# A three-round graph kernel in which all 4689 row gathers are issued by GpSimd, instead of 4596 by GpSimd and 93 by two other queues

## The chip, the cores and the metric

The kernel runs on one core of one Trainium2 chip. The metric is the device time of one execution in microseconds (us); the span is the time from the first to the last instruction of a profiled execution.

## What is computed

Three rounds of message passing run over one graph of 12,500 nodes and 200,000 edges, every node carrying 128 float32 features. In each round every edge fetches the row of its source node, multiplies it by the edge's weight, and adds it to its destination node. The reference, cut to that:

```python
h = jnp.maximum(_layernorm(x, axis=-1), 0.0)
# two relational layers: round 0 and round 1
for r in range(4):
    m = m + (edge_type == r)[:, None] * (h[src] @ W[r])
out = segment_sum(m * ew[:, None], dst) + h @ root + bias
# relu after the first layer; then x = x + (second layer)
h = jnp.maximum(_layernorm(x, axis=-1), 0.0)
# round 2
agg = segment_sum(edge_weight[:, None] * h[src], dst)
x = x + agg @ W.T + b
```

The edges come sorted by destination.

## The kernel before

**Chunks, groups, units, rounds.** 128 edges are a chunk, four chunks a group, four groups a unit of 16 chunks. There are 1563 chunks, thus 98 units, in each of the three rounds: 4689 chunks in all. The rows of a chunk are 128 rows of 512 bytes, taken from a table in DRAM by node number: `table0` in round 0 (the first 64 chunks come from `x` itself), `table1` in round 1, `table2` in round 2. The tables of rounds 1 and 2 are written by the round before, so a round's first gather waits for the last store of the round before it (`table_ready`, L585).

**Who fetches.** GpSimd (POOL in the profile) gathers a chunk with one indirect DMA (L558) into one of 64 slots of `rows`. It waits for the index list of the unit (`s_idx`), and, from unit 12 on, at the second chunk of each group for TensorE to have begun the group two before it (`paced`, `s_begun`, L574). It skips the chunks for which `is_single` holds. These are chunk 12 (`SK`) of some units: of every fourth unit (`by_sp`: 23 in round 0, 24 in each of rounds 1 and 2) and, in rounds 1 and 2 only, of one further unit in eight (`by_act`: 11 a round). The rows of the first kind are fetched by SyncE (SP), those of the second by ScalarE (ACT), one row with one DMA: `single_rows` (L481) and `act_rows` (L777) load eight row addresses from an SBUF list into registers and issue eight DMAs of 512 bytes with them (L502, L798). A quarter of a chunk is fetched per unit by SP, an eighth by ACT, between their other work. The rows land in `spare` and `spare_a`, two buffers each, and TensorE reads the chunk from there (`chunk_rows`, L281). Four loads at the start (L409, L412) and seven VectorE instructions (L1194 to L1202) prepare the address lists.

**Who uses the rows.** For each chunk TensorE multiplies the gathered rows by a 0/weight matrix that sends edges to destinations (L975 in round 0, 192 columns; L1016 in rounds 1 and 2, 48 columns). In round 0 the four relations' sums of a unit are then mixed with four matmuls (L893), and a node tile is finished (L915 and neighbours). VectorE (DVE) builds the matrices and adds the sums into `acc`; ScalarE copies results out of PSUM; SP stores finished tiles. All orders are written out by hand, engine by engine; no scheduler is involved.

Of the kernel before, what the change touches and what calls it, by code (L numbers as in the profile page):

```python
# [4 lines left out]
P = 128  # L5
CG = 4
UG = 4
UC = CG * UG
RING = 4
# [5 lines left out]
OB = 8  # L15
SE = 4
AE = 8
# [6 lines left out]
def build(nc, x, src, dst, etype, weight, W1, root1, b1, W2, root2, b2, W3, b3, out):  # L24
# [16 lines left out]
    NO = NU // SE  # L41
    AO = NU // AE
# [7 lines left out]
    SK = UC - CG  # L50
# [13 lines left out]
    row_bytes = 4 * D  # L64
    in_bytes = [t.rearrange("n d -> (n d)").unsqueeze(0).bitcast(mybir.dt.uint8) for t in (table0, table1, table2)]
# [3 lines left out]
    with ctx:  # L69
# [19 lines left out]
        spare = sb("spare", [P, 2, D])  # L89
        single_src, single_type = sb("single_src", [NO, P], i32), sb("single_type", [NO, P], i32)  # L90
        spare_a = sb("spare_a", [P, 2, D])
        act_src, act_type = sb("act_src", [AO, P], i32), sb("act_type", [AO, P], i32)
        act_at = [sb(f"act_at{r}", [AO, P], i32) for r in range(2)]
        single_at = [sb(f"single_at{r}", [NO, P], i32) for r in range(3)]

# [65 lines left out]
        s_single = [[sem(f"s_single{r}{b}") for b in range(2)] for r in range(3)]  # L161
        s_single_at = sem("s_single_at")
        s_single_list = sem("s_single_list")
        s_by_act = [sem(f"s_by_act{b}") for b in range(2)]
# [68 lines left out]
        def by_sp(r, u):  # L233

            return u % SE == SE - 1 and (r > 0 or u >= SE)

        def is_single(r, u, k=SK):

            return k == SK and (by_sp(r, u) or by_act(r, u))

        def by_act(r, u):

            return r > 0 and u % AE == 1 and AE < u < AO * AE

        def act_number(r, u):

            return (r - 1) * (AO - 1) + u // AE - 1

        def single_number(r, j):

            return r * NO + j - 1

        def single_buffer(n):

            return spare[:, n % 2, :]

        def single_gathers(r, u):

            units_so_far = [(p, w) for p in range(r + 1) for w in range(u % RING, NU - 1 if p < r else u + 1, RING)]
            return 16 * sum(not is_single(p, w) for p, w in units_so_far)  # L260

        def wait_rows(eng, r, u, k):

            if u == NU - 1:
                eng.wait_ge(s_tail[k], 16 * (r + 1))
            elif is_single(r, u, k) and by_act(r, u):
                n = act_number(r, u)
                eng.wait_ge(s_by_act[n % 2], 16 * P * (n // 2 + 1))
            elif is_single(r, u, k):
                n = single_number(r, u // SE)  # L270
                so_far = len(range(n, single_number(r, 0 if r else 1) - 1, -2))
                eng.wait_ge(s_single[r][n % 2], 16 * P * so_far)
            elif k == SK:
                eng.wait_ge(rows_signal(u, k), single_gathers(r, u))
            elif k % CG < CG - 1:
                v = u % RING
                per_round = NI if v < last_units - 1 else NI - 1
                both = 2 if k % CG == CG - 2 else 1
                eng.wait_ge(s_row[v * UG + k // CG][k % CG], 16 * both * (r * per_round + u // RING + 1))

        def chunk_rows(r, u, k):  # L281

            if is_single(r, u, k) and by_act(r, u):
                return spare_a[:, act_number(r, u) % 2, :]
            if is_single(r, u, k):
                return single_buffer(single_number(r, u // SE))
            return rows[:, u % RING * UC + k, :]
# [65 lines left out]
        def _(eng):  # L353
# [52 lines left out]

            last = NO * SE * UC * P
            for to, arr in ((single_src, src), (single_type, etype)):
                eng.dma_start(to[:, :], arr[0:last].rearrange("(j c e) -> j c e", c=SE * UC, e=P)[:, (SE - 1) * UC + SK, :]  # L409
                              ).then_inc(s_single_list, 16)  # L410
            for to, arr in ((act_src, src), (act_type, etype)):
                eng.dma_start(to[:, :], arr[0:AO * AE * UC * P].rearrange("(j c e) -> j c e", c=AE * UC, e=P)[:, UC + SK, :]  # L412
                              ).then_inc(s_single_list, 16)

# [66 lines left out]
            def single_rows(r, j, lo, hi):  # L481

                n = single_number(r, j)
                if lo == 0:
                    if n == 0:
                        eng.wait_ge(s_single_at, 7)
                    elif n > 1:
                        r0, j0 = divmod(n - 1, NO)
                        u = j0 * SE + SE - 1
                        if r0 == 0:  # L490
                            eng.wait_ge(s_half, 2 * u + 2)
                        else:
                            eng.wait_ge(s_agg, (r0 - 1) * NU + u + 1)
                numbers, table = single_at[r], in_bytes[r]
                to = single_buffer(n).bitcast(mybir.dt.uint8)
                for p in range(lo, hi, OB):
                    found = nc.values_load_multi_w_load_instructions(
                        numbers[j:j + 1, p:p + OB], engines=(mybir.EngineType.SP,), min_val=0,
                        max_val=table.shape[1] - row_bytes,
                        skip_runtime_bounds_check_because="the lists name nodes of the graph alone")[1]  # L500
                    for k in range(OB):
                        eng.dma_start(to[p + k:p + k + 1, :], table[0:1, bass.ds(found[k], row_bytes)]  # L502
                                      ).then_inc(s_single[r][n % 2], 16)

            def singles(r, u):

                if u < 2:
                    if r > 0:
                        single_rows(r, 0, u * P // 2, (u + 1) * P // 2)
                else:  # L510
                    j, part = divmod(u + 2, SE)
                    if 0 < j < NO:
                        single_rows(r, j, part * P // SE, (part + 1) * P // SE)

            for u in range(NU):
                if u % 2 == 0 and 2 <= u < NT - 2:
                    next_h(u - 1)
                if u > 2:
                    table1_out(u - 3)
                    if u % 2 == 0 and u < NT:  # L520
                        next_x(u - 3)
                singles(0, u)
# [4 lines left out]
            for u in range(NU):  # L527
                if u % 2 == 0 and u > 2:
                    table2_out(u - 4)
                singles(1, u)  # L530
# [4 lines left out]
            for u in range(NU):  # L535
                if u % 2 == 0 and u > 2:
                    out_pair(u - 4)
                singles(2, u)
# [8 lines left out]
        def _(eng):  # L547
# [14 lines left out]
            def gather_unit(table, r, i, v):  # L562
# [7 lines left out]
                for k in range(chunks_of(u)):  # L570
# [4 lines left out]
                    if not is_single(r, u, k):  # L575
                        gather(table, v * UC + k, rows_signal(u, k))
# [41 lines left out]
        def _(eng):  # L618
# [158 lines left out]
            def act_rows(r, u):  # L777

                j, part = divmod(u + AE - 1, AE)
                if not 0 < j < AO:  # L780
                    return
                n = act_number(r, j * AE + 1)
                if part == 0:
                    if j == 1:
                        eng.wait_ge(s_single_at, 7)
                        for s in range(2):
                            eng.wait_ge(s_stored[s], stored_by(r, s, 0))
                    if n > 1:
                        r0, j0 = divmod(n - 2, AO - 1)
                        eng.wait_ge(s_agg, r0 * NU + (j0 + 1) * AE + 2)  # L790
                table = in_bytes[r]
                for p in range(part * P // AE, (part + 1) * P // AE, OB):
                    found = nc.values_load_multi_w_load_instructions(
                        act_at[r - 1][j:j + 1, p:p + OB], engines=(mybir.EngineType.Activation,), min_val=0,
                        max_val=table.shape[1] - row_bytes,
                        skip_runtime_bounds_check_because="the lists name nodes of the graph alone")[1]
                    for k in range(OB):
                        eng.dma_start(spare_a[p + k:p + k + 1, n % 2, :].bitcast(mybir.dt.uint8),  # L798
                                      table[0:1, bass.ds(found[k], row_bytes)]).then_inc(s_by_act[n % 2], 16)

            def fast(r):

                def unit(i, v):
# [6 lines left out]
                    act_rows(r, u)  # L810
# [259 lines left out]
        def _(eng):  # L1070
# [122 lines left out]
            eng.wait_ge(s_single_list, 64)  # L1193
            eng.tensor_scalar(single_at[0][:, :], single_src[:, :], float(row_bytes), None, ALU.mult).then_inc(s_single_at, 1)  # L1194
            eng.tensor_scalar(single_at[2][:, :], single_src[:, :], float(2 * row_bytes), None, ALU.mult).then_inc(s_single_at, 1)
# [321 lines left out]
```

## Time and profile before

| | |
|---|---|
| device time, median of 3 runs | 5777.22 us (5776.45 to 5778.41) |
| span of the profiled execution | 5774.9 us |
| GpSimd busy | 4343.6 us (75%) |
| TensorE busy | 3158.5 us (55%) |
| VectorE busy | 1415.7 us (25%) |
| ScalarE busy | 439.1 us (8%) |
| mean busy share of the 16 DMA engines | 0.27 in round 0, 0.23 later |

No device time of the profiled execution itself is given apart from its span; the median of the runs is 2.3 us above that span. Busy time counts only data work: instructions that load registers, wait or issue a DMA on SP or ACT are not in it. For GpSimd's indirect DMAs the busy time is that of writing the descriptors, not that of the transfer. In a list of instructions, the number in square brackets is the idle time ahead of an instruction and what ended it; "issue" means that nothing which the profile shows was waited for.

### The profile page before, as it was taken

Reading aid. Unit: us, or ns where it says so; the run is one execution under the profiler, and the core shown is the slowest. Engines: PE = TensorE matmul, PEld = TensorE weight load, DVE = VectorE, ACT = ScalarE, POOL = GpSimd, SP = SyncE. Lnnn points to the kernel's source line nnn. Section 1 sums busy time; section 2 is a strip of 40 time slices with the busy share of each in tenths; the row PEclk is TensorE's granted clock in tenths of the full one; section 3 lists DMA queues with packets and bytes.
Section 4 is the critical chain, followed back from the end, with each engine's and each line's share of the span. In section 5 each row is a group of like instructions: output and inputs, shape, how many; then the busy total and the mean of one; then the engine's idle time right before and its main releaser. Section 6 shows DMA issues by size and latency. Waiting matters only on the chain.

```text
span 5774.9 us, 61089 instructions
## 1 busy us (share of the span) xinstructions
PE 3158.5 (55%) x11399; PEld 2521.8 (44%) x11399; DVE 1415.7 (25%) x5042; ACT 439.1 (8%) x1183; POOL 4343.6 (75%) x4604
## 2 busy tenths in 40 slices
PE   3766666666666545444444444444444445444454
PEld 2655544544555434333334443434444444444443
DVE  7433333333333222122212222211111111111111
ACT  5111111111111000000000000000000000000000
POOL 7777777777777677777777777777777777777777
PEclk7878788788877655555555555555555555555555
DMA  6222222222222222222222222222222222222222
GB/s 173 82 76 74 73 75 74 73 75 74 73 75 74 61 62 62 61 60 62 62 60 61 62 62 60 62 59 60 62 62 60 62 62 60 62 62 61 60 62 58
DMA packets 285830, 392.59 MB, mean 68 GB/s; under 512 B 92011, under 2 KB 199360, under 8 KB 285440
## 3 DMA queue, kind: packets, MB, share of 16 engines
q0 software_dynamic: 147072, 301.50, 20.0%
q1 hardware_dynamic: 132736, 85.70, 4.9%
q14 instruction: 299, 2.45, 0.1%
q8 instruction: 91, 1.49, 0.1%
q10 hardware_dynamic: 5632, 1.45, 0.1%
HBM read 336.95 MB, written 51.34 MB: 67 GB/s over the span
## 4 chain that ended last, share of the span: by engine, by line
POOL 74%; issue 24%; PE 1%; DMA 1%; DVE 0%; ACT 0%; POOLq 0%; DVEq 0%
POOL rows L558 74%; DMA rows<-table,idx 1%; PE bank L975 0%; PE bank L915 0%; PE bank L893 0%; PE bank L908 0%; PE bank L923 0%; DMA table<-st 0%; DMA table<-sums 0%; DMA st<-in_src_dram 0%; PE bank L924 0%; DVE win L1342 0%; PE bank L1016 0%; DVE acc L1223 0%; POOLq L69 0%
## 5 line engine op out<-in xcount | busy, mean ns | idle before, releaser
L558 POOL DMA_INDIRECT rows<-table,idx x4532 | 4276.9, 944 | 1402.1 <-issue 1378.0
L1016 PE MATMUL bank<-win,rows 128*128 128x48 f32 x6112 | 1816.9, 424 | 1938.7 <-DMA rows<-table,idx 1917.4
L1016 PEld LDWEIGHTS bank<-win,rows 128*128 128x128 f32 x6112 | 1474.6, 317 | 2281.5 <-DMA rows<-table,idx 2261.1
L975 PE MATMUL bank<-win,rows 128*128 128x192 f32 x3080 | 850.0, 404 | 634.9 <-DMA rows<-table,idx 490.2
L975 PEld LDWEIGHTS bank<-win,rows 128*128 128x128 f32 x3080 | 587.4, 226 | 846.9 <-DMA rows<-table,idx 670.2
L1223 DVE TENSOR_TENSOR acc<-acc,bank 128x48 f32 x1173 | 237.8, 203 | 1106.0 <-PE bank L893 956.6
L1342 DVE TENSOR_SCALAR win<-iota,key,sw_col 128x192 f32<-128x192 f32 x1563 | 501.5, 391 | 18.2 <-PE bank L908 16.2
L688 ACT ACTIVATE tile_T<-acc 128x128 f32<-128x128 f32 x196 | 60.4, 309 | 2852.5 <-DVE acc L1223 2852.5
L1285 DVE TENSOR_SCALAR idx<-src_col 128x16 int32<-128x16 int32 x98 | 18.5, 191 | 829.7 <-PE bank L1016 829.7
L893 PE MATMUL bank<-sums,W1s 128*128 128x192 f32 (+1 forms) x784 | 218.7, 445 | 0.4 <-ACT sums L736 0.4
L1372 DVE TENSOR_TENSOR bank<-bank,rel 128x384 f32<-128x384 f32 x392 | 218.6, 558 | 0.7 <-issue 0.2
L1292 DVE SCALAR_TENSOR_TENSOR idx<-src_col,type_col 128x16 int32<-128x16 int32 x98 | 18.5, 191 | 772.1 <-PE bank L1016 772.1
L893 PEld LDWEIGHTS bank<-sums,W1s 128*128 128x128 f32 x784 | 205.1, 280 | 0.9 <-ACT sums L736 0.9
L1273 DVE TENSOR_TENSOR st<-bank,x_rows 128x128 f32<-128x128 f32 x98 | 28.6, 292 | 709.3 <-PE bank L947 709.3
L1094 DVE BATCH_NORM_STATS2 stats<-bank 128x6 f32<-128x128 f32 x98 | 29.2, 299 | 677.9 <-PE bank L945 677.9
L915 PE MATMUL bank<-W2s,tile_T 128*128 128x512 f32 x194 | 147.9, 858 | 0.0
L1376 DVE TENSOR_TENSOR win<-bank,w_col 128x384 f32<-128x384 f32 x196 | 109.0, 556 | 6.8
L1376 DVE TENSOR_TENSOR win<-bank,sw_col 128x384 f32<-128x384 f32 x196 | 109.0, 556 | 6.8
L623 ACT ACTIVATE std<-mv,eps 128x1 f32<-128x1 f32 (+3 forms) x127 | 37.2, 293 | 822.3 <-DVE mv L1100 822.3
L701 ACT ACTIVATE acc<-bank,b2s 128x128 f32<-128x128 f32 x98 | 36.0, 367 | 740.8 <-PE bank L924 740.8
L736 ACT ACTIVATE sums<-bank 128x384 f32<-128x384 f32 x196 | 85.6, 495 | 5.6 <-PE bank L975 5.6
L678 ACT ACTIVATE hT<-bank 128x128 f32<-128x128 f32 x98 | 27.2, 277 | 756.6 <-PE bank L901 756.6
(123 smaller groups left out, 1235.4 us busy)
## 6 DMA issues: line engine op xcount, KB each, us to landing
spare<-table SPq DMA_DIRECT2D x9088, 0.5 KB
rows<-table,idx POOLq DMA_INDIRECT x4532, 2.5
spare_a<-table ACTq DMA_DIRECT2D x2816, 0.5 KB
table<-st SPq DMA_DIRECT2D x146, 256.0 KB, 2.4
x_rows<-table SPq DMA_DIRECT2D x49, 128.0 KB
x_rows<-in_x_dram SPq DMA_DIRECT2D x48, 128.0 KB
h_rows<-table SPq DMA_DIRECT2D x48, 128.0 KB, 2.3
out_dram<-st SPq DMA_DIRECT2D x48, 128.0 KB, 2.1
```

Of the source, the lines that this page charges most:

```text
L558: eng.indirect_dma_start(out=rows[:, slot, :], out_offset=None, in_=table[:, :], in_offset=bass.IndirectOffsetOnAxis(ap=idx[:, slot:slot + ...
L623: eng.activation(std[:, p, 0:n], mv[:, p, 0:n, 1], ACT.Sqrt, bias=eps[:, 0:1]).then_inc(s_std, 1)
L688: eng.activation(tile_T[:, s, :], columns(t), ACT.Copy).then_inc(s_prep, 1)
L736: eng.activation(sums[:, v % 2, 2 * h:2 * h + w, :].rearrange("p g w -> p (g w)"), half_ps[v % 2 * 2 + h][:, 0:w * RW], ACT.Copy).then_inc ...
L893: ins = eng.matmul(mix_ps[:, 0:w], W1s[:, k, :], rhs(k), start=(k == 0), stop=(k == R - 1))
L915: eng.matmul(wide_of(t)[:, :], inner_of(t, s), W2s[:, :, :].rearrange("p r d -> p (r d)"), start=True, stop=True).then_inc(s_fin, 1)
L975: ins = eng.matmul(half_ps[v % 2 * 2 + h][:, q % 2 * RW:(q % 2 + 1) * RW], chunk_rows(0, u, q * CG + k), wide[:, v % 2, q * CG + k, :], st ...
L1016: ins = eng.matmul(agg_of(u, v, q)[:, q * W:(q + 1) * W], chunk_rows(r, u, q * CG + k), window[:, slot, :], start=(k == 0), stop=(k == n - 1))
L1223: eng.tensor_tensor(a, a, sums_ps, ALU.add).then_inc(s_acc, 1)
L1342: ins = eng.tensor_scalar(wide[:, v % 2, q * CG + k, :], iota[:, 0:RW], key0[:, bass.ds(c, 1)], sw_col[:, bass.ds(c, 1)], ALU.is_equal, AL ...
L1372: eng.tensor_tensor(match_ps[:, 0:n, :], iota_ps.unsqueeze(1).to_broadcast([P, n, W]), rel[:, bass.ds(c + lo, n)].unsqueeze(2).to_broadcas ...
L1376: eng.tensor_tensor(slots, match_ps[:, 0:n, :], wt[:, bass.ds(c + lo, n)].unsqueeze(2).to_broadcast([P, n, W]), ALU.mult).then_inc(s_windo ...
```

## The change

SP and ACT fetch no rows any more. The functions that choose, number, issue and await such chunks are removed, with their buffers, lists and semaphores; GpSimd's `if` goes, so that it gathers every chunk into `rows`; TensorE reads every chunk from `rows` and waits on the semaphores of `rows` alone.

```diff
-OB = 8
-SE = 4
-AE = 8
...
-        spare = sb("spare", [P, 2, D])
-        single_src, single_type = sb("single_src", [NO, P], i32), sb("single_type", [NO, P], i32)
-        spare_a = sb("spare_a", [P, 2, D])
...
-        def by_sp(r, u):
-
-            return u % SE == SE - 1 and (r > 0 or u >= SE)
...
-        def by_act(r, u):
-
-            return r > 0 and u % AE == 1 and AE < u < AO * AE
...
             if u == NU - 1:
                 eng.wait_ge(s_tail[k], 16 * (r + 1))
-            elif is_single(r, u, k) and by_act(r, u):
-                n = act_number(r, u)
-                eng.wait_ge(s_by_act[n % 2], 16 * P * (n // 2 + 1))
-            elif is_single(r, u, k):
...
-                eng.wait_ge(s_single[r][n % 2], 16 * P * so_far)
-            elif k == SK:
-                eng.wait_ge(rows_signal(u, k), single_gathers(r, u))
             elif k % CG < CG - 1:
...
                     if paced(r, u, k):
                         eng.wait_ge(s_begun, u * UG + k // CG + (r * NG + 1 - LEAD))
-                    if not is_single(r, u, k):
-                        gather(table, v * UC + k, rows_signal(u, k))
+                    gather(table, v * UC + k, rows_signal(u, k))
...
-            for to, arr in ((single_src, src), (single_type, etype)):
-                eng.dma_start(to[:, :], ...
...
-                singles(0, u)
...
-                    act_rows(r, u)
...
-            eng.wait_ge(s_single_list, 64)
-            eng.tensor_scalar(single_at[0][:, :], single_src[:, :], float(row_bytes), None, ALU.mult).then_inc(s_single_at, 1)
```

Line numbers shift with the removed code: the gather is L558 before and L453 after. On GpSimd's queue nothing changes but the count of the gathers. Before:

```order
L558 DMA rows<-in_x_dram,idx 128x128 x64
L583 TENSOR_LOAD flag
L583 ISA x2
L605 COMPARE_AND_BRANCH
L558 DMA rows<-table,idx 128x128 x4532
```

And after, at the same place:

```order
L453 DMA rows<-in_x_dram,idx 128x128 x64
L477 TENSOR_LOAD flag
L477 ISA x2
L499 COMPARE_AND_BRANCH
L453 DMA rows<-table,idx 128x128 x4625
```

4532 gathers from the tables become 4625: 93 more, which are the 71 chunks of SP and the 22 of ACT.

On SP's queue, early in round 0, `L428` (`L360` after) stores a tile of `table1`, `L388` loads the next tiles, and `L497`/`L502` are the address loads and the row DMAs. Before:

```order
L388 DMA x_rows<-in_x_dram 128x2x128
L497 TENSOR_LOAD single_at
L502 DMA spare<-table 1x512 x8
L497 TENSOR_LOAD single_at
L502 DMA spare<-table 1x512 x8
L497 TENSOR_LOAD single_at
L502 DMA spare<-table 1x512 x8
L497 TENSOR_LOAD single_at
L502 DMA spare<-table 1x512 x8
L428 DMA table<-st 128x512
```

And after:

```order
L328 DMA x_rows<-in_x_dram 128x2x128
L360 DMA table<-st 128x512
L328 DMA h_rows<-table 128x2x128
L360 DMA table<-st 128x512
```

What is left on SP keeps its order; only the row DMAs between are gone.

## Rows read from the trace of the kernel before

**Rows 1.** The page's chain that ended last, shares by engine and line.

```profile
POOL 74%; issue 24%; PE 1%; DMA 1%; DVE 0%; ACT 0%; POOLq 0%; DVEq 0%
```

**Rows 2.** Groups by line, GpSimd: count | busy us, mean ns | idle before, releaser.

```profile
L558 POOL DMA_INDIRECT rows<-table,idx x4532 | 4276.9, 944 | 1402.1 <-issue 1378.0 <-DMA table<-sums 12.0 <-DMA table<-st 8.5
L558 POOL DMA_INDIRECT rows<-in_x_dram,idx x64 | 64.5, 1008 | 20.4 <-issue 19.2 <-DVE idx L1088 1.2
```

**Rows 3.** Timeline, GpSimd: first and last table gather of each round; start, us.

```profile
88.12 0.94 POOL L558 DMA_INDIRECT rows<-table,idx  x1 [0.30 <-issue]
...
1930.67 0.94 POOL L558 DMA_INDIRECT rows<-table,idx  x1 [0.30 <-issue]
1943.57 0.94 POOL L558 DMA_INDIRECT rows<-table,idx  x1 [11.96 <-DMA table<-sums]
...
3850.01 0.94 POOL L558 DMA_INDIRECT rows<-table,idx  x1 [0.30 <-issue]
3859.43 0.94 POOL L558 DMA_INDIRECT rows<-table,idx  x1 [8.47 <-DMA table<-st]
...
5765.93 0.94 POOL L558 DMA_INDIRECT rows<-table,idx  x1 [0.30 <-issue]
```

**Rows 4.** Waits of GpSimd: us in total, times, longest us.

```profile
POOL rows L558 <- PE bank L975: 3.7, 12, 0.3
```

**Rows 5.** Instructions at `spare` and `spare_a`: ns min/median/max, first and last start.

```profile
L502 SPq DMA_DIRECT2D spare<-table x9088: 227/228/440, 97.6 to 5678.1; - x198
L798 ACTq DMA_DIRECT2D spare_a<-table x2816: 213/213/532, 1989.0 to 5608.8; - x188
```

**Rows 6.** Timeline, GpSimd, 48:80, before the first row transfer.

```profile
48.06 0.94 POOL L558 DMA_INDIRECT rows<-in_x_dram,idx  x1 [0.30 <-issue]
...
79.27 0.94 POOL L558 DMA_INDIRECT rows<-in_x_dram,idx  x1 [0.30 <-issue]
```

**Rows 7.** Timeline, GpSimd and SP, 470:485, during row transfers.

```profile
470.36 0.94 POOL L558 DMA_INDIRECT rows<-table,idx  x1 [0.30 <-issue]
470.61 12.84 SPq L502 DMA_DIRECT2D spare<-table  x32
...
482.85 0.94 POOL L558 DMA_INDIRECT rows<-table,idx  x1 [0.30 <-issue]
```

**Rows 8.** Timeline, VectorE and GpSimd, where their instructions meet.

```profile
33.11 1.77 DVE L1144 TENSOR_TENSOR rel<-key_col,base_f 128x1560 f32<-128x1560 f32 x1
33.22 2.49 POOL L558 DMA_INDIRECT rows<-in_x_dram,idx  x1 [0.30 <-issue]
...
71.09 0.42 DVE L1194 TENSOR_SCALAR single_at<-single_src 24x128 int32<-24x128 int32 x1
...
71.78 0.94 POOL L558 DMA_INDIRECT rows<-in_x_dram,idx  x1 [0.30 <-issue]
...
72.28 0.27 DVE L1202 SCALAR_TENSOR_TENSOR single_at<-single_src,single_at 24x128 int32<-24x128 int32 x1
```

**Rows 9.** Windows: busy us of each engine, TensorE's granted clock, DMA share, GB/s.

```profile
330.00:1930.00 1600.00, 1074.77 (x3991) 817.26 (x3992) 515.90 (x1783) 186.36 (x488) 1209.30 (x1282) 0.81 0.27 74
1010.00:1020.00 10.00, 7.95 (x21) 5.55 (x22) 4.49 (x15) 0.00 (x0) 7.56 (x8) 0.52 0.21 54
```

**Rows 10.** Timeline, TensorE, 1010:1020, in a stretch at the lower clock.

```profile
1010.32 3.49 PE L975 MATMUL bank<-win,rows 128*128 128x192 f32 x8 [1.80 <-DMA rows<-table,idx]
1015.45 1.65 PE L975 MATMUL bank<-win,rows 128*128 128x192 f32 x4 [1.64 <-DMA rows<-table,idx]
1016.89 0.63 PE L908 MATMUL bank<-hT,root1s 128*128 128x128 f32 x2
...
1019.87 2.40 PE L975 MATMUL bank<-win,rows 128*128 128x192 f32 x10
```

**Rows 11.** The chain of waits, 236:246: start, us, what.

```profile
239.81 2.57 PE bank L893 x8
```

More of the change, by code:

```diff
@@ L40, in build @@
     NI = -(-NU // RING)
-    NO = NU // SE
-    AO = NU // AE
     last_units = NU - (NI - 1) * RING
@@ L49, in build @@
     RAW = RING * UG
-    SK = UC - CG
     LASTQ = NG - (NU - 1) * UG - 1
@@ L63, in build @@
     table2 = nc.dram_tensor("table2", (NT * P, 2 * D), fp32, kind="Internal").ap()
-    row_bytes = 4 * D
-    in_bytes = [t.rearrange("n d -> (n d)").unsqueeze(0).bitcast(mybir.dt.uint8) for t in (table0, table1, table2)]
     gathered = (table0, table1.rearrange("n (r d) -> (n r) d", d=D), table2.rearrange("n (a d) -> (n a) d", d=D))
@@ L88, in build @@
         rows = sb("rows", [P, NSLOT, D])
-        spare = sb("spare", [P, 2, D])
-        single_src, single_type = sb("single_src", [NO, P], i32), sb("single_type", [NO, P], i32)
-        spare_a = sb("spare_a", [P, 2, D])
-        act_src, act_type = sb("act_src", [AO, P], i32), sb("act_type", [AO, P], i32)
-        act_at = [sb(f"act_at{r}", [AO, P], i32) for r in range(2)]
-        single_at = [sb(f"single_at{r}", [NO, P], i32) for r in range(3)]
         win = sb("win", [P, WIN])
@@ L160, in build @@
         s_begun = sem("s_begun")
[L161 to L164, printed above, removed]
         s_idx_part, s_agg_part = sem("s_idx_part"), sem("s_agg_part")
@@ L231, in rows_signal @@
             return s_tail[k] if u == NU - 1 else s_row[u % RING * UG + k // CG][min(k % CG, CG - 2)]
-        def by_sp(r, u):
-            return u % SE == SE - 1 and (r > 0 or u >= SE)
-        def is_single(r, u, k=SK):
-            return k == SK and (by_sp(r, u) or by_act(r, u))
-        def by_act(r, u):
-            return r > 0 and u % AE == 1 and AE < u < AO * AE
[L245 to L260, printed above, removed]
         def wait_rows(eng, r, u, k):
@@ L265, in wait_rows @@
                 eng.wait_ge(s_tail[k], 16 * (r + 1))
-            elif is_single(r, u, k) and by_act(r, u):
-                n = act_number(r, u)
-                eng.wait_ge(s_by_act[n % 2], 16 * P * (n // 2 + 1))
-            elif is_single(r, u, k):
-                n = single_number(r, u // SE)
-                so_far = len(range(n, single_number(r, 0 if r else 1) - 1, -2))
-                eng.wait_ge(s_single[r][n % 2], 16 * P * so_far)
-            elif k == SK:
-                eng.wait_ge(rows_signal(u, k), single_gathers(r, u))
             elif k % CG < CG - 1:
@@ L281, in chunk_rows @@
         def chunk_rows(r, u, k):
[L283 to L286, printed above, removed]
             return rows[:, u % RING * UC + k, :]
@@ L405, in _ @@
                 eng.dma_start(to, fr).then_inc(s_weights, 16)
-            last = NO * SE * UC * P
-            for to, arr in ((single_src, src), (single_type, etype)):
[L409 to L413, printed above, removed]
             for b in range(NB):
@@ L479, in out_pair @@
                     load_x2(t + XR)
[L481 to L513, printed above, removed]
             for u in range(NU):
@@ L529, in _ @@
                     table2_out(u - 4)
-                singles(1, u)
             for t in range(NT - 4, NT, 2):
@@ L537, in _ @@
                     out_pair(u - 4)
-                singles(2, u)
             for t in range(NT - 4, NT, 2):
@@ L775, in first_round @@
                     own_out(t)
[L777 to L799, printed above, removed]
             def fast(r):
@@ L1191, in clear_rest @@
                 eng.memset(acc[:, ZB * BT * P:ACC], 0.0).then_inc(s_zero, 1)
-            eng.wait_ge(s_single_list, 64)
-            eng.tensor_scalar(single_at[0][:, :], single_src[:, :], float(row_bytes), None, ALU.mult).then_inc(s_single_at, 1)
-            eng.tensor_scalar(single_at[2][:, :], single_src[:, :], float(2 * row_bytes), None, ALU.mult).then_inc(s_single_at, 1)
-            eng.tensor_scalar(single_at[1][:, :], single_type[:, :], float(row_bytes), None, ALU.mult).then_inc(s_single_at, 1)
-            eng.tensor_scalar(act_at[1][:, :], act_src[:, :], float(2 * row_bytes), None, ALU.mult).then_inc(s_single_at, 1)
-            eng.tensor_scalar(act_at[0][:, :], act_type[:, :], float(row_bytes), None, ALU.mult).then_inc(s_single_at, 1)
-            eng.wait_ge(s_single_at, 5)
-            eng.scalar_tensor_tensor(out=act_at[0][:, :], in0=act_src[:, :], scalar=float(R * row_bytes),
-                                     in1=act_at[0][:, :], op0=ALU.mult, op1=ALU.add).then_inc(s_single_at, 1)
-            eng.scalar_tensor_tensor(out=single_at[1][:, :], in0=single_src[:, :], scalar=float(R * row_bytes),
-                                     in1=single_at[1][:, :], op0=ALU.mult, op1=ALU.add).then_inc(s_single_at, 1)
             eng.wait_ge(s_flag, 1)
```

## The prediction

> **What bounds the kernel now.** I read the chain that ended last first: 98% of the span is GpSimd's, 74% busy and 24% "issue", and no other engine has more than 1% [rows 1]. Such a split means that one engine is never waited for by anything but itself. The groups by line then say what it does: one instruction, the indirect DMA, 4532 + 64 = 4596 times, some 944 ns of work each, with 1402 us of idle time ahead of them, nearly all put down to "issue" and only 12.0 and 8.5 us to stores of tables [rows 2]. The reader is to see that this idle time is not a wait: it is a fixed step between one gather and the next. The timeline of the first and last gather of each round [rows 3] gives the period:
>
> - round 0: 1476 table gathers start from 88.12 to 1930.67, 1842.55 us over 1475 steps, 1.2492 us each;
> - round 1: 1528 (1563 chunks less 24 less 11) from 1943.57 to 3850.01, 1906.44 us over 1527 steps, 1.2485 us;
> - round 2: 1528 from 3859.43 to 5765.93, 1906.50 us over 1527 steps, 1.2485 us.
>
> The three counts add up to the 4532 of the page. Last I looked for any gather that is held back by a consumer: 12 of them name TensorE as releaser, none for over 0.3 us [rows 4], which is the ordinary step (0.30 of idle ahead of nearly every gather, rows 3). So GpSimd issues gathers at its own rate from 4 us to 5766 us, but for two seams between the rounds, and everything else follows.
>
> **The change, part by part.**
>
> *The 93 chunks.* SP's 9088 row DMAs are 71 chunks, ACT's 2816 are 22 [rows 5]; 71 is 23 in round 0 and 24 in each later round. All lie inside a round, at a place where GpSimd today goes straight from chunk 11 to chunk 13 of a unit. Each becomes one more gather in an unbroken row of gathers, so its price is one period, and nothing covers it since the row itself is the path. Round 0: 23 x 1.2492 = 28.7 us. Rounds 1 and 2: 70 x 1.2485 = 87.4 us. Sum: 116.1 us.
>
> *What the row DMAs cost today.* Their issue is on SP's and ACT's queues, 0.23 and 0.21 us each [rows 5]; neither is in the chain, so its removal brings nothing by itself. Whether the 512-byte transfers slow the gathers can be read directly. Before the first of them (97.6 us), 25 steps from 48.06 to 79.27 take 31.21 us, 1.2484 each [rows 6]. While SP issues 32 of them in a row, 10 steps from 470.36 to 482.85 take 12.49 us, 1.249 each [rows 7]. The difference, 0.6 ns, is within the rounding of a hundredth of a us at the ends. The bounds: below, a tax of 0.6 ns on 4596 gathers is given back, 2.8 us; above, none. I take none.
>
> A rule of the Trainium skill bears on this. Its page "DMA: Bandwidth & Descriptors", under "Issuing engines are not separate DMA queues" and in its "Rules for kernel authors", says that DMAs started by any engine run on the same 16 DMA engines and interleave, so that spreading them helps no bandwidth and saves only the issue time. By the first half undoing the spread would cost nothing; by the second it costs the whole issue time. This trace says which half counts here: the DMA engines are busy for 0.27 of round 0 [rows 9], and the issuing engine sets every step.
>
> *VectorE's seven small instructions*, from 71.09 to 72.55 us, go, and the four list loads of SP. Two of the prices could only be gains: a gather that runs beside them would come out longer than 0.94 us. The one at 71.78 takes 0.94 [rows 8]. Zero, and below zero at most their own 1.5 us.
>
> The Trainium skill has the mechanism that I looked for there: "SBUF — State Buffer", under "Who interferes with whom", has VectorE and GpSimd share a port pair which certain VectorE instructions hold, so that descriptors can't be written meanwhile. Elsewhere this trace shows such a case, a gather of 2.49 us beside an instruction of 1.77 us that starts 0.11 before it [rows 8]; at the removed ones it shows none. By the rule the change could give back 1.5 us, by the rows nothing.
>
> *TensorE* reads 93 chunks from another buffer, with the same matmuls. Its waits for single chunks become waits on the gathers' semaphores, which come in order. It has 1600 us for 1075 us of work in round 0 [rows 9], and a unit will now last 16 periods always, where a unit with a removed chunk lasted 15: 18.7 us becomes 20.0. It gets more slack, not less. The pace waits stand at the same chunks, and nothing is queued behind them that moves.
>
> *The seams* stay: the 11.96 and 8.47 us of idle time at the two round changes [rows 3] are the way of the last chunk through TensorE, ScalarE and a store, in units that had no single chunk. So does the tail, from the last gather at 5765.93 to the end at 5774.9. I put 0 on them, from -1 to +1 us.
>
> **Sum.** 5774.9 + 116.1 = 5891.0 us of span; the median of the runs stands 2.3 us above the profiled span, so 5893.3 us, 2.0% slower. I forecast 5893.
>
> **The rivals.**
>
> *A: the row transfers tax the gathers, and their removal pays for the added ones (not slower).* The place would be the 0.94 or the 0.30 us of every gather. To come out even, the period must fall to 1.2485 x 4596 / 4689 = 1.2237 us, by 24.8 ns. For it speaks that both kinds of transfer share the DMA engines. Against it: the period without them is already on record at 1.2484 [rows 6]. Each ns of tax would be worth 4.7 us (4689 gathers); at a tax of 24.8 ns the time is 5777, at one of 3 ns 5879. It decides from 22.3 ns on, where the loss would fall under 0.2%.
>
> *B: TensorE becomes the bound in round 0 (slower still).* Its granted clock averages 0.81 there and falls to 0.52 in stretches [rows 9], about the lower level of 1.2 GHz. If a slightly thinner flow of chunks kept it there for good, a unit would take: 16 chunks at 0.72 us (start to start, two chunks from 1015.45 to 1016.89) to 0.87 us (3.49 for four) = 11.5 to 14.0 [rows 10]; the mix, 2.57 [rows 11]; the finished tile, 1016.89 to 1019.87 = 2.98 [rows 10]; something under 0.5 for the remaining transpose, an estimate from the four small matmul pieces within that 2.98. That is 17.5 to 20.0 us against 19.99 of gathers. At the upper end some wait would show at the pace semaphore, and I put 0.2 us a unit on it, one step of rounding of these terms: 98 x 0.2 = 20 us, so 5913. Against it: in the very stretch at 0.52 GpSimd was busy 7.56 of 10 us, as everywhere.
>
> *C: the edges give something back.* All the small terms at their favourable ends: 2.8 + 1.5 + 1 = 5.3 us, so 5888. There is nothing in the rows for more than a part of it.
>
> *D: the change doesn't do what it says,* for instance if gathers were not added. The order of GpSimd's queue shows 4625 table gathers in place of 4532, so I give it nothing.
>
> **How the numbers follow.** The forecast with its small terms (5888 to 5897; C is its lower edge) 0.93; B and anything like it 0.03; A in part, slower still but under the range, 0.01; A in full 0.03. The range for 8 times in 10 is 5887 to 5898: the runs of the kernel before spread over 2 us and the small terms over 5. A difference under 0.2%, 11.6 us, can't be told from none. Of A in full, 0.01 is faster by over that and 0.02 within it; all the rest, 0.97, is slower.
>
> **What would show it right or wrong.** GpSimd's group of table gathers should count 4625 at 944 ns with about 1430 us of idle ahead. The period in each round should be 1.2485 to 1.2492. The first table gather of round 1 should start near 1943.57 + 28.7 = 1972.3, that of round 2 near 3859.43 + 28.7 + 43.7 = 3931.8, the last gather near 5765.93 + 116.1 = 5882.0. The seams should stay near 12.0 and 8.5 us. The hardware queues of SP and ACT should lose 11904 transfers, and the DMA share hardly move. The prediction is wrong if the period differs by more than 2 ns (A), or if gathers name TensorE as releaser for more than 0.3 us (B).

## The result and the profile after

The kernel after the change takes 5891.47 us (median of 4 runs, 5890.39 to 5902.65) against 5777.56 us before (4 runs, 5776.45 to 5778.41). The ratio is 1.0202, interval 1.0188 to 1.0217: it is slower by 2%. The forecast was 5893 us, its range 5887 to 5898.

The profiled execution is the longest of the four, 5902.65 us with a span of 5900.5; the other three have spans of 5888.4 to 5889.7. What is particular to it is told apart below, with a second profile of the same kernel.

The group of table gathers after, in the columns of [rows 2]:

```profile
L453 POOL DMA_INDIRECT rows<-table,idx x4625 | 4375.5, 946 | 1430.6 <-issue 1404.6 <-DMA table<-sums 11.9 <-DMA table<-st 8.4
```

93 more table gathers, 98.6 us more of their busy time and 28.5 us more of idle time ahead of them. The seams between the rounds are what they were, 11.9 and 8.4 us. The mean of one gather reads 946 ns instead of 944.

The chain that ended last, by engine, is still GpSimd's and its "issue", as in [rows 1]:

```profile
POOL 73%; issue 24%; PE 1%; DMA 1%; DVE 1%; ACT 1%; SPq 0%; POOLq 0%; ACTq 0%; DVEq 0%
```

The waits of GpSimd after, as [rows 4]:

```profile
POOL rows L453 <- PE bank L844: 4.6, 15, 0.3
...
POOL rows L453 <- DVE idx L1159: 1.1, 1, 1.1
```

TensorE is named 15 times, again never for more than the ordinary 0.3 us. One wait is new, 1.1 us (0.8 more than the ordinary step) for an index list that VectorE writes.

The DMA queues of the page, before and then after:

```profile
q0 software_dynamic: 147072, 301.50, 20.0%
q1 hardware_dynamic: 132736, 85.70, 4.9%
...
q10 hardware_dynamic: 5632, 1.45, 0.1%
```
```profile
q0 software_dynamic: 150048, 307.60, 20.1%
q1 hardware_dynamic: 114440, 80.97, 4.5%
```

ACT's queue (q10) is gone; q0 carries 93 gathers more, at 32 packets each. The DMA engines' mean load stays at a quarter, so nothing in these rows speaks for a lack of bandwidth, before or after.

### The profile page after: what moved, and what is told of

It reads as the page before. It is cut to its first block, busy times and chain, and to the rows that moved or that the text cites. A ratio compares the mean times of both kernels' runs of the same rounds, so it can differ in the third digit from the quotient of the medians.

```text
span 5900.5 us, 35868 instructions
## 1 busy us (share of the span) xinstructions
PE 3201.2 (54%) x11399; PEld 2549.7 (43%) x11399; DVE 1415.0 (24%) x5035; ACT 439.7 (7%) x1183; POOL 4440.8 (75%) x4697
## 4 chain that ended last, share of the span: by engine, by line
POOL 73%; issue 24%; PE 1%; DMA 1%; DVE 1%; ACT 1%; SPq 0%; POOLq 0%; ACTq 0%; DVEq 0%
POOL rows L453 73%; DMA rows<-table,idx 1%; PE bank L844 0%; ACT acc L522 0%; PE bank L784 0%; PE bank L762 0%; SPq L310 0%; DVE stats L963 0%; SPq L299 0%; DVE win L1200 0%; DMA win<-in_edge_type_dram 0%; ACT rows L522 0%; ACT acc L563 0%; PE bank L777 0%; PE bank L792 0%
## 5 line engine op out<-in xcount | busy, mean ns | idle before, releaser
L453 POOL DMA_INDIRECT rows<-table,idx x4625 | 4375.5, 946 | 1430.6 <-issue 1404.6
L885 PE MATMUL bank<-win,rows 128*128 128x48 f32 x6252 | 1859.6, 424 | 2010.9 <-DMA rows<-table,idx 1988.3
L885 PEld LDWEIGHTS bank<-win,rows 128*128 128x128 f32 x6252 | 1508.2, 317 | 2367.3 <-DMA rows<-table,idx 2348.3
L844 PE MATMUL bank<-win,rows 128*128 128x192 f32 x3126 | 864.5, 408 | 647.2 <-DMA rows<-table,idx 503.5
L844 PEld LDWEIGHTS bank<-win,rows 128*128 128x128 f32 x3126 | 607.3, 229 | 857.2 <-DMA rows<-table,idx 680.5
L792 PEld LDWEIGHTS bank<-tile_T,root2s 128*128 128x128 f32 x194 | 53.0, 274 | 79.2 <-issue 79.2
```

Source lines behind the costliest of these rows:

```text
L453: eng.indirect_dma_start(out=rows[:, slot, :], out_offset=None, in_=table[:, :], in_offset=bass.IndirectOffsetOnAxis(ap=idx[:, slot:slot + ...
L792: eng.matmul(own_ps, root2s[:, :], inner_of(t, s), start=True, stop=False)
L844: ins = eng.matmul(half_ps[v % 2 * 2 + h][:, q % 2 * RW:(q % 2 + 1) * RW], chunk_rows(0, u, q * CG + k), wide[:, v % 2, q * CG + k, :], st ...
L885: ins = eng.matmul(agg_of(u, v, q)[:, q * W:(q + 1) * W], chunk_rows(r, u, q * CG + k), window[:, slot, :], start=(k == 0), stop=(k == n - 1))
```

## The experiments

**The square of gathers and row transfers.** The change adds gathers and removes row transfers at once. Two kernels fill the other corners. In a theory's name, a tax is time that a row transfer would add to a gather, in ns. The interval of each measured ratio below is some 5 to 8 us wide to either side, while the runs of one kernel spread over 1 to 4 us in most cases.

*Rows kept:* GpSimd gathers everything and the row transfers stay, awaited and not read.

```diff
-            elif is_single(r, u, k) and by_act(r, u):
+                return
+            if is_single(r, u, k) and by_act(r, u):
...
-            elif k == SK:
-                eng.wait_ge(rows_signal(u, k), single_gathers(r, u))
-            elif k % CG < CG - 1:
+            if k % CG < CG - 1:
...
-            if is_single(r, u, k) and by_act(r, u):
-                return spare_a[:, act_number(r, u) % 2, :]
-            if is_single(r, u, k):
-                return single_buffer(single_number(r, u // SE))
...
-                    if not is_single(r, u, k):
+                    if True:
```

> GpSimd gathers all 4689 chunks, and SP and ACT go on fetching their 93 chunks into spare and spare_a; TensorE waits for both copies and reads the one in rows. Nothing is left out. Theory T (every gather costs one period of 1.2485 to 1.2492 us on GpSimd's queue, and the row transfers cost the gathers nothing): the kernel before + 116.1 us, 5891 to 5894, equal within 2 us to the kernel after the change. Theory A (the row transfers tax each gather by t ns): 4.7 us above the kernel after the change for every ns of t; with the 0.6 ns that the rows before would still allow, 2.8 us above it. Theory W (TensorE's wait for the row transfers held something back): above the kernel after the change, with a wait of GpSimd on TensorE of over 0.3 us.

Measured: 5893.25 us (5 runs, 5891.34 to 5894.40; before on the same chip 5776.19), ratio 1.0202, interval 1.0188 to 1.0216. Theory T holds: with the row transfers in place the added gathers cost 117.1 us. W is out, since GpSimd's waits on TensorE stay at 0.3 us each:

```profile
POOL rows L553 <- PE bank L970: 2.4, 8, 0.3
```

*No fetch:* neither the 93 gathers nor the row transfers.

```diff
+            elif is_single(r, u, k):
+                return
             elif is_single(r, u, k) and by_act(r, u):
...
-            if is_single(r, u, k) and by_act(r, u):
-                return spare_a[:, act_number(r, u) % 2, :]
-            if is_single(r, u, k):
-                return single_buffer(single_number(r, u // SE))
...
         def singles(r, u):
+            return
...
         def act_rows(r, u):
+            return
```

> The 93 chunks are fetched by nobody: GpSimd gathers 4596 as before, SP and ACT issue no row transfers. Left out: TensorE takes for these 93 chunks whatever rows stand in the slot. It is the other corner of the square with the rows-kept kernel. Theory T: the kernel before, unchanged within 2 us, 5775.5 to 5779.5. Theory A: below it by 4.6 us for every ns of tax; with 0.6 ns, 5775. If the 2 us by which the change cost less than 116.1 us come from the row transfers or their preparation, about 5775.5.

Measured: 5775.80 us (11 runs, 5773.72 to 5777.89) against 5776.19, ratio 0.9999, interval 0.9990 to 1.0008. 11904 transfers of 512 bytes, their address loads and the consumer's waits on them are gone (the four list loads and VectorE's seven instructions stay), and the time moves by 0.4 us, far less than the interval. Rival A in its full size is refuted: it needed 24.8 ns a gather, 114 us.

**The parts.** *SP's part alone,* and *ACT's part alone*:

```diff
         def by_sp(r, u):
-            return u % SE == SE - 1 and (r > 0 or u >= SE)
+            return False
...
         def singles(r, u):
+            return
```

> Only SP's part of the change: its 71 chunks go to GpSimd, ACT keeps its 22. Theory T: 23 x 1.2492 + 48 x 1.2485 = 88.7 us above the kernel before, 5866. Theory A with the full tax on SP's side (SP has 76% of the transfers): less than 88.7 by 3.5 us for every ns.

```diff
         def by_act(r, u):
-            return r > 0 and u % AE == 1 and AE < u < AO * AE
+            return False
...
         def act_rows(r, u):
+            return
```

> Only ACT's part: its 22 chunks go to GpSimd, SP keeps its 71. Theory T: 22 x 1.2485 = 27.5 us above the kernel before, 5805; together with the SP part the two come to the whole, 116.1. Theory A: less than 27.5 by 1.1 us for every ns.

Measured: 5864.19 (5 runs, ratio 1.0152, interval 1.0138 to 1.0166) and 5804.18 us (5 runs, 1.0049, 1.0035 to 1.0063) against 5776.19, which is 88.0 us for 71 chunks and 28.0 us for 22: 1.239 and 1.273 us a chunk, where 88.7 and 27.5 were expected. The two add up to 116.0 us. The price goes by the number of gathers, whichever engine had the chunk. That the sums agree to half a microsecond is closer than the intervals can vouch for.

**A second profile, and more transfers.** The changed kernel once more, and the rows-kept kernel with `AE = 4` in place of 8, so that 117 chunks are fetched beside the full set of gathers.

> The kernel after the change once more, beside the kernel with even more row transfers on the same chip. Its profiled execution showed a period of 1.2507 us where its other executions were 12 us shorter. Theory T with a run-to-run drift of GpSimd's own step: most executions at 5889 to 5893, in the profile a period of 1.2482 to 1.2485 in the later rounds, unless the profiled execution is again one of the longer ones; then 1.2495 to 1.251 in all rounds alike. Theory A small (a tax of 0.3 ns, as the periods 1.2485 with row transfers and 1.2482 without them suggest): 1.4 us below the kernel with its row transfers kept.

> As the rows-kept kernel (GpSimd gathers everything, the copies in spare and spare_a are fetched and awaited, and not read), but ScalarE fetches twice as often (AE = 4: 46 chunks instead of 22), so that there are 117 chunks of row transfers, 14976 of 512 bytes. Nothing is left out. Theory T: as the kernel after the change within 3 us, 5891 to 5895. Theory A small: 0.3 ns x 117/93 over 4689 gathers = 1.8 us above it. Theory A full would give over 100 us above it.

Measured: 5892.34 us (5 runs, 5890.97 to 5893.86) and 5892.89 us (5 runs, 5891.62 to 5895.15), against 5776.42. The medians differ by 0.55 us, less than the spread of either. In the profiles the period can be read finer than in the times, from the first and the last gather of round 2 as in [rows 3]. The changed kernel again, timeline of GpSimd:

```profile
3933.07 0.94 POOL L453 DMA_INDIRECT rows<-table,idx  x1 [8.52 <-DMA table<-st]
...
5882.77 0.94 POOL L453 DMA_INDIRECT rows<-table,idx  x1 [0.30 <-issue]
```

The kernel with 117 chunks of transfers:

```profile
3933.04 0.94 POOL L553 DMA_INDIRECT rows<-table,idx  x1 [8.59 <-DMA table<-st]
...
5883.73 0.94 POOL L553 DMA_INDIRECT rows<-table,idx  x1 [0.30 <-issue]
```

And the kernel in which nobody fetches the 93:

```profile
3857.28 0.94 POOL L557 DMA_INDIRECT rows<-table,idx  x1 [8.42 <-DMA table<-st]
...
5763.25 0.94 POOL L557 DMA_INDIRECT rows<-table,idx  x1 [0.30 <-issue]
```

Over 1562, 1562 and 1527 steps these are 1.2482, 1.2488 and 1.2482 us. With [rows 3] (1.2485) a small order appears: no transfers in the round 1.2482, 35 chunks of them 1.2485, 47 chunks 1.2488. Whether the transfers make it can be asked of the same round, split into work and idle time: all its gathers but the first, in the changed kernel again, in the rows-kept kernel and in the one with 117 chunks.

```profile
L453 POOL DMA_INDIRECT rows<-table,idx x1562 | 1473.7, 943 | 476.0 <-issue 476.0
L553 POOL DMA_INDIRECT rows<-table,idx x1562 | 1473.6, 943 | 476.6 <-issue 476.6
L553 POOL DMA_INDIRECT rows<-table,idx x1562 | 1474.2, 944 | 476.5 <-issue 474.4 <-PE bank L1011 2.1
```

The idle time is 0.6 us longer with transfers, and no longer still with more of them. The kernel before against the one in which nobody fetches shows the same sign, 465.7 and 465.3 us over 1527 gathers. What sets the kernel with 117 chunks apart is 0.6 us more of work, and that can't be put down to its transfers: in round 0, where it issues the same ones as the rows-kept kernel, its gathers take 0.4 us longer as well (1872.76 and 1872.40 us over 1498 steps). So at most a tax of about 0.3 ns a gather is left, in rounds 1 and 2: some 0.9 us over their 3056 gathers in the kernel before, an estimate from the two periods. It isn't shown to be more than a difference between executions: it comes from one or two profiles per kernel, is below what the times resolve, and the first profile of the changed kernel, without any transfer, has 476.3 us of idle time in the same view.

**The other direction.** The kernel before with ScalarE fetching twice as often in rounds 1 and 2, 24 gathers fewer:

```diff
-AE = 8
+AE = 4
```

> The other direction: the kernel before with AE = 4, so that ScalarE fetches 46 chunks in place of 22 and GpSimd gathers 24 fewer, 4572. Theory T: 24 x 1.2485 = 30.0 us below the kernel before, 5746, faster than both kernels. Rival S (ScalarE's row issue, 0.41 us a row from 6.54 us for 16 rows, 13 us of each 20 us unit, delays its copies, and TensorE and the pace wait after them): not below, or GpSimd waits on TensorE for over 0.3 us.

Measured: 5746.46 us (5 runs, 5745.28 to 5747.48) against 5776.42, ratio 0.9948, interval 0.9934 to 0.9962. That is 30.0 us less, as T says, and it beats both kernels, by half a per cent and by two and a half. Rival S is not in the time, but its beginning is in the trace. TensorE waits for every chunk that ScalarE fetched. From the view of `spare_a`, who waited for it, us and times:

```profile
  PE bank L1016: 135.5, 46
```

And the first such chunk in the timeline, where the last quarter of its rows is issued until 2061.4, within the unit that uses it:

```profile
2047.82 13.59 ACTq L798 DMA_DIRECT2D spare_a<-table  x32
...
2062.56 0.66 PE L1016 MATMUL bank<-win,spare_a 128*128 128x48 f32 x2 [3.15 <-DMA spare_a<-table]
2063.02 2.33 PE L1016 MATMUL bank<-win,rows 128*128 128x48 f32 x10
```

The reader is to see that TensorE stands for 3 us (135.5 us over 46 chunks), then takes five chunks in 2.3 us, where GpSimd issues one in 1.25, and so catches up. The pace wait allows that lag, so GpSimd never notices. In the kernel before, the same view shows no wait for `spare_a` at all. The last thing late has moved close: the next doubling on ScalarE would need some 27 us of issue in a unit of 20, an estimate from 13.59 us for 32 rows.

## Why the prediction was right, point by point

**So GpSimd issues gathers at its own rate, but for two seams.** Right. In every profile GpSimd's idle time is "issue", two seams, and at the start of round 0 one wait of up to 3.7 us, told below, which the forecast had no term for.

**93 periods, 116.1 us.** Right. Measured 113.9 us by the medians of the first comparison, 115.9 us in the second (5892.34 less 5776.42), 116.0 us as the sum of the two parts, 117.1 us with the transfers kept. The mean of these four is 115.7. Part of the closeness is luck, since small terms cancel. In the second profile of the changed kernel the last gather starts 0.8 us after the forecast's 5882.0: round 0 began 1.8 us early, lost 3.4 us in one wait and 0.8 us by a slightly longer step (1.2497 us without that wait, where 1.2492 was assumed), the first seam was 0.8 us shorter, and rounds 1 and 2 ran 0.9 us faster.

**"I take none" for the tax of the row transfers.** Right within what can be seen. At most about 0.3 ns are left in rounds 1 and 2, inside the 0.6 ns that was left open, and none can be read in round 0, where the step of the full set of gathers was 1.2497 us in the second profile of the changed kernel and 1.2497 in the rows-kept kernel, each without its one wait. The 1.8 us by which the first comparison came out under the forecast (5893.3 against 5891.47) are no larger than the spread of the runs and have no shown cause.

**VectorE's seven instructions, zero.** Nothing is seen of them in the time: the rows-kept kernel has them and the changed one has not, and 5893.25 and 5892.34 us differ by 0.9, the small tax included. The gather of 2.49 us that the prediction set beside them [rows 8] met a `tensor_tensor` of 1560 columns, another kind of instruction, so it says little about what these seven small ones could do.

Something else at the start was missed: a wait in round 0 that the profile before did not show. The second profile of the changed kernel, timeline of all engines, cut to the chain:

```profile
86.33 0.94 POOL L453 DMA_INDIRECT rows<-table,idx  x1 [0.30 <-issue]
...
95.89 2.75 PE L762 MATMUL bank<-sums,W1s 128*128 128x192 f32 x8
...
100.50 4.67 ACT L563 ACTIVATE acc<-acc 128x5376 uint32<-128x5376 uint32 x1
...
105.30 0.88 DVE L1081 TENSOR_TENSOR acc<-acc,bank 128x48 f32 x3 [3.32 <-ACT acc L563]
...
109.70 0.94 POOL L453 DMA_INDIRECT rows<-table,idx  x1 [3.70 <-DVE idx L1159]
```

GpSimd reaches the first table gather 1.8 us earlier than in [rows 3]. That is not the change: its first 64 gathers, which run beside VectorE's work, took 62.7 us of work here and 64.5 before, and the kernel with ACT's part alone, which keeps the seven instructions, is at its first table gather at 86.85 us too. It waits 3.70 us for an index list at 108 us. VectorE writes that list late because it waits for ScalarE to clear its share of `acc`, and ScalarE began that late because TensorE was slow. In the first profile of the changed kernel ScalarE waited 2.94 us for TensorE just before, not 5.54, began to clear at 98.35 us, and the list was written at 107.11 us, not 109.26. The windows 93:98.8 of the second and then of the first profile, columns as in [rows 9]:

```profile
93.00:98.80 5.80, 5.55 (x17) 5.20 (x17) 3.98 (x6) 0.26 (x3) 4.28 (x5) 0.53 0.20 53
93.00:98.80 5.80, 3.15 (x18) 2.92 (x19) 3.98 (x8) 2.86 (x9) 4.56 (x5) 1.00 0.30 81
```

TensorE's granted clock was 0.53 there, about 1.2 GHz, against 1.00, and the eight mixing matmuls took 2.75 us in place of 1.46. In the other profiles GpSimd's wait at this place is 0 to 1.1 us. The wait is worth 0 to 3.4 us beyond the ordinary step. Why the clock was low in that execution, the traces don't show: in the 14 us from 78 to 92 us TensorE had been busy for 9.7 us in the second profile and for 10.1 in the first.

**TensorE gets more slack; the seams and the tail stay.** Right: seams 11.9 and 8.4 us, the tail 8.9 us (5891.59 to 5900.5) against 9.0. Rival B did not show as it was put: the granted clock in round 0 was 0.80 after and 0.81 before, and no gather waited for TensorE for over 0.3 us. Its cause, a stretch at the lower clock that reaches GpSimd, did show once, at 93 us, by way of ScalarE and VectorE and for one wait. The first profile of the changed kernel has, columns as in [rows 9]:

```profile
330.00:1930.00 1600.00, 1070.93 (x3920) 818.09 (x3919) 510.32 (x1759) 183.68 (x480) 1210.05 (x1280) 0.80 0.26 72
```

What would have happened with the clock at its lower level all through round 0 was not tried.

**The marks set for the profile after** were the first gathers of rounds 1 and 2 at 1972.3 and 3931.8 us and the last at 5882.0. The second profile has 1973.87, 3933.07 and 5882.77. The first profile has 1975.18, 3938.07 and 5891.59: it runs away steadily, 2.2 ns a gather, which the test "wrong if the period differs by more than 2 ns (A)" would have taken for rival A with the wrong sign. It belongs to that execution and not to the kernel.

## What to carry to other kernels

When one engine issues a fixed instruction without a break, and its idle time is a constant step and not a wait, the price of moving work onto it is count times period, and it can be written down closely: 116.1 us forecast, 113.9 to 117.1 measured. Read the period from the first and the last start of a stretch, not from the mean busy time: here 0.94 us of work hide a step of 1.25. Bandwidth says nothing in such a case: the same bytes moved on the same quarter-busy DMA engines, and only the choice of who issues them was worth 116 us. And an engine off the path is watched at the start, where buffers are still being prepared: there a slower TensorE made GpSimd's list 2.2 us late.

## What was not expected of the hardware

GpSimd's step is not quite the same in every execution. In the first profile of the changed kernel rounds 1 and 2 ran at 1.2507 us a gather (1975.18 to 3928.71 and 3938.07 to 5891.59, 1562 steps each), in the second at 1.2482, with the same code. The difference, 2.4 ns over 4689 gathers, is some 11 us, and the two executions differ by 5902.65 - 5893.86 = 8.8 us, the second having lost 2.6 us more at its start. The SP-part kernel's profiled execution was of this kind too, with 1.2496 and 1.2497 us in rounds 1 and 2, 5870.62 us against 5863.16 to 5864.96 in its other four, and one of the 15 executions of the kernel before beside it took 5781.9. The difference between the two profiles lies in the work and not in the fixed idle time: the table gathers have 4365.7 us of work and 1406.5 of "issue" in the second profile, where the first has 4375.5 and 1404.6. What sets it was not found out. All three long executions stand first in their series, but others that stand first are not long: 5776.45, the shortest of its four, and 5774.0, the second shortest of the eleven without a fetch.
